# A fused audio tower on one core: rounding of the gated row moved to ScalarE, small scales to GpSimd, and three reorderings

## What was changed

ScalarE gets a stage of its own that does the two roundings of the gated row (two activations with Copy, with scale and bias) behind the copy of the transposed probabilities. GpSimd gets two stages: the scales of the hidden products (two small products, with prepared factors) and the output's scale. VectorE loses these; its reciprocal of the variance becomes a stage of its own that stands behind the small operations of the row's scale, and the router's maximum now stands ahead of the gating of the heads. On TensorE pv0 moves from behind ffn_out to just behind the scores.

```diff
@@ TensorE
-                          (probs_turn, 4), (router_mm, 6), (scores1, 3), (yq_turn, 2),
-                          (gated_turn, 5), (ffn_out, 2), (pv0, 1), (pv1, 4), (project1, 5),
+                          (probs_turn, 4), (router_mm, 6), (scores1, 3), (pv0, 1),
+                          (yq_turn, 2), (gated_turn, 5), (ffn_out, 2), (pv1, 4), (project1, 5),
                           (xq_turn, 1), (v1, 3)], NT)
@@ ScalarE
-                act.wait_ge(sem("scales"), t + 1)
+                act.wait_ge(sem("scales"), 2 * (t + 1))
+            def round_y(t):
+                act.wait_ge(sem("y_scale"), t + 1)
+                act.activation(yz, yz, ACT.Copy, scale=small[0:ROWS, 20:21], bias=ROUND)\
+                    .then_inc(sem("y_rounded"), 1)
+                act.wait_ge(sem("y_rounded"), t + 1)
+                at_least(act, sem("yq_turned"), t)
+                act.activation(yq, yz, ACT.Copy, bias=-ROUND).then_inc(sem("yq"), 1)
-                          (probsT_copy, 4), (yqT_copy, 2), (outT_copy, 5), (softmax_exp, 3),
+                          (probsT_copy, 4), (round_y, 2), (yqT_copy, 2), (outT_copy, 5), (softmax_exp, 3),
@@ VectorE, once ahead of the pipelines
+            link(v.tensor_scalar(UP_GATE[:, 0:1], S_IN, 1.0 / 127, None, ALU.mult))
+            link(v.tensor_scalar(UP_GATE[:, 1:2], S_IN, -1.0 / 127, None, ALU.mult))
+            link(v.tensor_scalar(OUT_127, S_OUT, 1.0 / 127, None, ALU.mult))
@@ VectorE, pipeline
-            def hidden_scales(t):
-                link(v.tensor_scalar(s(11), s(8), S_IN[0:ROWS, :], 1.0 / 127, ALU.mult, ALU.mult))
-                v.tensor_tensor(s(13), s(11), s(11), ALU.mult)
-                v.tensor_scalar(s(12), s(11), -1.0, None, ALU.mult).then_inc(sem("scales"), 1)
             def quantise_y(t):
                 ...
                 link(v.reciprocal(s(19), s(18)))
-                link(v.tensor_scalar(s(20), s(19), s(29), 127.0, ALU.mult, ALU.mult))
-                link(v.tensor_scalar(yz, yz, s(20), ROUND, ALU.mult, ALU.add))
-                at_least(v, sem("yq_turned"), t)
-                v.tensor_scalar(yq, yz, ROUND, None, ALU.subtract).then_inc(sem("yq"), 1)
-                link(v.tensor_scalar(s(21), s(18), S_OUT[0:ROWS, :], 1.0 / 127, ALU.mult, ALU.mult))
+                v.tensor_scalar(s(20), s(19), s(29), 127.0, ALU.mult, ALU.mult).then_inc(sem("y_scale"), 1)
             def add_ffn_norm(t):
+                v.wait_ge(sem("out_scale"), t + 1)
             def variance(t):
                 ...
+            def inverse_variance(t):
                 v.wait_ge(sem("var64"), t + 1)
                 v.reciprocal(ivar64[:, :], var64[:, :]).then_inc(sem("ivar"), 1)
-            pipeline(v, [(silu, 2), (variance, 5), (quantise_y, 2), (gate_heads, 5),
-                          (router_max, 6), (row_max, 3), (add_attn0, 1), (quantise, 1),
-                          (hidden_scales, 1), (router_prob, 6), (product, 4), (first_shift, 0),
+            pipeline(v, [(silu, 2), (variance, 5), (quantise_y, 2), (inverse_variance, 5),
+                          (router_max, 6), (gate_heads, 5), (row_max, 3), (add_attn0, 1), (quantise, 1),
+                          (router_prob, 6), (product, 4), (first_shift, 0),
                           (add_ffn_norm, 2), (first_signs, 0), (mean_heads, 4),
                           (add_attn1_norm, 5)], NT)
@@ GpSimd
+            def hidden_scales(t):
+                g.wait_ge(sem("xq"), t + 1)
+                g.tensor_tensor(small[0:ROWS, 11:13], small[0:ROWS, 8:9].to_broadcast([ROWS, 2]),
+                                UP_GATE[0:ROWS, :], ALU.mult).then_inc(sem("scales"), 1)
+                g.wait_ge(sem("scales"), 2 * t + 1)
+                g.tensor_tensor(small[0:ROWS, 13:14], small[0:ROWS, 11:12], small[0:ROWS, 11:12], ALU.mult)\
+                    .then_inc(sem("scales"), 1)
+            def out_scale(t):
+                g.wait_ge(sem("y_scale"), t + 1)
+                at_least(g, sem("h2"), t)
+                g.tensor_tensor(small[0:ROWS, 21:22], small[0:ROWS, 18:19], OUT_127[0:ROWS, :], ALU.mult)\
+                    .then_inc(sem("out_scale"), 1)
-            pipeline(g, [(powers("y", 28), 2), (scale_squares, 5), (powers("quant", 26), 1),
-                          (powers("x2", 30), 2), (add_bias, 2), (deviation, 4),
-                          (powers("h3", 32, 2), 5), (residual, 5)], NT)
+            pipeline(g, [(powers("y", 28), 2), (scale_squares, 5), (out_scale, 2),
+                          (powers("quant", 26), 1), (hidden_scales, 1), (powers("x2", 30), 2),
+                          (add_bias, 2), (deviation, 4), (powers("h3", 32, 2), 5),
+                          (residual, 5)], NT)
```

More of the change, by code:

```diff
@@ L353, in build @@
         W_MEAN = scal[:, 28:29]
+        UP_GATE, OUT_127 = scal[:, 29:31], scal[:, 31:32]
         @block.sync
@@ L1177, in quantise @@
                 v.tensor_scalar(xq, xz, ROUND, None, ALU.subtract).then_inc(sem("xq"), 1)
-            def hidden_scales(t):
-                s = lambda a: small[0:ROWS, a:a + 1]
-                link = chain(v, "scales_step", t, 1)
-                link(v.tensor_scalar(s(11), s(8), S_IN[0:ROWS, :], 1.0 / 127, ALU.mult, ALU.mult))
-                v.tensor_tensor(s(13), s(11), s(11), ALU.mult)
-                v.tensor_scalar(s(12), s(11), -1.0, None, ALU.mult).then_inc(sem("scales"), 1)
             def silu(t):
                 s = lambda a: small[0:ROWS, a:a + 1]
-                link = chain(v, "y_step", t, 6, own=1)
+                link = chain(v, "y_step", t, 3, own=1)
                 v.wait_ge(sem("up"), t + 1)
@@ L1206, in quantise_y @@
                 s = lambda a: small[0:ROWS, a:a + 1]
-                link = chain(v, "y_step", t, 6, first=1, own=5)
+                link = chain(v, "y_step", t, 3, first=1, own=2)
                 v.wait_ge(sem("ymax"), t + 1)
```

## The program it belongs to

```python
def activation_quant(x):
    scale = 127.0 / jnp.maximum(jnp.max(jnp.abs(x), axis=-1, keepdims=True), EPS_Q)
    return jnp.clip(jnp.round(x * scale), -128, 127) / scale
def bitlinear(x, w, g):            # x quantised, w ternary
    x_norm = rmsnorm(x, g)
    ...
h = bitlinear(x, w_in, g_in)       # 192 -> 2 x 512
up, gate = jnp.split(h, 2, axis=-1)
y = jax.nn.silu(gate) * up
return bitlinear(y, w_out, g_out)  # 512 -> 192
...
# layer 1 attention, 12 heads of 64
product = jnp.einsum('bhij,bhjd->bhid', attn, v)
mean = jnp.mean(product, axis=1, keepdims=True)
variance = jnp.var(product, axis=1, ddof=1, keepdims=True)
log_probs = -0.5 * (LOG2PI + jnp.log(variance) - 0.5 * (product - mean) ** 2 / variance)
log_probs = jnp.sum(log_probs, axis=-1) - jnp.sum(jnp.log(jnp.sqrt(variance)), axis=-1)
out = jnp.einsum('bhij,bhjd->bhid', log_probs[..., None] * attn, v)
```

## The kernel as it stood

| | us |
|---|---|
| median of 3 runs (lowest to highest) | 669.82 (669.46 to 672.21) |
| the profiled execution: its time / its span | 671.33 / 669.5 |
| PE busy in the span | 485.1 (72%) |
| DVE | 396.7 (59%) |
| ACT | 305.9 (46%) |
| POOL | 168.8 (25%) |

### Profiler output for the unedited kernel

How to read it: one execution, slowest core, us unless ns; L and a number is a source line. 1 busy time by engine, 2 the same in 40 slices (tenths; PEclk the granted TensorE clock), 3 DMA queues, 4 the chain that set the end, 5 groups by cost and what they waited for, 6 DMA issues and landing times.

```text
span 669.5 us, 11420 instructions
## 1 busy us (share of the span) xinstructions
PE 485.1 (72%) x3655; PEld 393.0 (59%) x3656; DVE 396.7 (59%) x948; ACT 305.9 (46%) x690; POOL 168.8 (25%) x186
## 2 busy tenths in 40 slices
PE   5943332276789878778898878877641499999994
PEld 1423221154577666666766756656531488999994
DVE  3378995455786898898878987764336311111110
ACT  2555653235464456466455655634010243434440
POOL 1010000011223233233143242132111233444441
PEclk9985555577988999999799999997555699999998
DMA  8300000000000000000000000076624522200000
GB/s 221 127 2 0 0 0 0 0 1 1 1 1 0 15 1 15 13 0 13 13 0 13 0 13 15 1 297 261 248 96 154 197 60 60 58 15 0 0 1 0
DMA packets 8043, 32.11 MB, mean 48 GB/s; under 512 B 2747, under 2 KB 5361, under 8 KB 6766
## 3 DMA queue, kind: packets, MB, share of 16 engines
q1 hardware_dynamic: 4878, 27.62, 11.8%
q0 software_dynamic: 3136, 4.13, 2.3%
HBM read 31.14 MB, written 5.68 MB: 55 GB/s over the span
## 4 chain that ended last, share of the span: by engine, by line
PE 36%; DVE 33%; issue 12%; POOL 7%; ACT 6%; DMA 4%; DVEq 1%; ACTq 0%; SPq 0%; POOLq 0%
PE bank L759 8%; PE bank L743 5%; POOL small L1416 3%; PE bank L748 3%; DVE var L1269 3%; PE bank L456 3%; PE bank L610 2%; DVE big L1213 2%; DVE rowmax L1240 2%; DMA w_mem<-rows_dram,slot_i 2%; POOL heads_mem L1453 2%; ACT big L776 2%; PE bank L600 2%; DVE factor L1278 2%; DVE mean L1262 2%
## 5 line engine op out<-in xcount | busy, mean ns | idle before, releaser
L776 ACT ACTIVATE big<-bank 125x500 f32<-125x500 f32 (+10 forms) x223 | 104.9, 514 | 190.3 <-PE bank L632 40.9
L1416 POOL TENSOR_TENSOR small<-small,cst 125x1 f32<-125x1 f32 (+1 forms) x52 | 38.2, 736 | 219.6 <-DVE small L1167 92.8
L1403 DVE SCALAR_TENSOR_TENSOR w_mem<-bank,w_mem 128x192 f32<-128x192 f32 x28 | 11.7, 418 | 105.1 <-PE bank L759 105.1
L759 PE MATMUL bank<-big,w_mem 128*128 x336 | 61.8, 334 | 0.0
L982 ACT ACTIVATE w_mem<-bank 128x384 f32<-128x384 f32 x56 | 24.4, 488 | 74.1 <-PE bank L748 73.9
L759 PEld LDWEIGHTS bank<-big,w_mem 128*128 128x128 f32 x336 | 53.9, 190 | 3.3
L1477 POOL DMA_INDIRECT w_mem<-rows_dram,slot_i x28 | 28.9, 1031 | 76.9 <-DVE w_mem L1403 64.8
L610 PE MATMUL bank<-big 125*125 125x65 f32 x312 | 45.8, 315 | 2.8 <-ACT big L776 2.8
L610 PEld LDWEIGHTS bank<-big 125*125 125x125 f32 x312 | 44.2, 230 | 3.9 <-issue 3.5
L949 ACT ACTIVATE big<-bank,nmax 125x125 f32<-125x125 f32 x156 | 41.4, 397 | 9.3 <-DVE nmax L1243 9.1
L535 PE MATMUL bank<-big,w_mem 128*128 128x125 f32 x312 | 39.9, 286 | 6.6 <-ACT big L776 6.6
(11 more groups left out here) (258 smaller groups left out, 999.5 us busy)
## 6 DMA issues: line engine op xcount, KB each, us to landing
big<-in_experts SPq DMA_DIRECT2D x8, 2304.0 KB, 10.1
rows_dram<-row SPq DMA_DIRECT2D x13, 219.7 KB
w_mem<-in_w_qkv SPq DMA_DIRECT2D x1, 1728.0 KB, 13.6
big<-in_w_in SPq DMA_DIRECT2D x1, 768.0 KB, 8.7
big<-in_frames SPq DMA_DIRECT2D x4, 156.2 KB
cst<-in_consts SPq DMA_DIRECT2D x1, 597.5 KB, 4.8
wo<-in_w_out SPq DMA_DIRECT2D x1, 576.0 KB, 13.9
w_mem<-rows_dram,slot_i POOLq DMA_INDIRECT x28, 2.2
```

Source lines behind the costliest of these rows:

```text
L759: mm = pe.matmul(bank[5 + p % 2][:, 0:DIM], hidT[p % 2][:, at * SLOTS:(at + 1) * SLOTS], big[:, bass.ds(own + (FF + REST + f * DIM), DIM)] ...
L776: return act.activation(out_, in_, ACT.Copy)
L1416: g.tensor_tensor(small[0:ROWS, a + n:a + 2 * n], small[0:ROWS, a:a + n], C("minus_half", ROWS)[:, 0:n], ALU.pow)\
```

## Measured

Run time went down by 2.7%.

The kernel after takes 654.97 us (median of 4 runs, 652.37 to 658.26), the kernel before 671.02 us (median of 4, 669.46 to 677.18): a ratio of 0.973, 95% interval 0.9683 to 0.9776, so 16 us or 2.7% faster. The forecast was 662 us.

The account below looks back on a forecast made before the run. The prediction took VectorE, with GpSimd's three tensor operations in its chain, to bound the roughly 25.4 us step. Gains of 0.7 to 0.9 us in about 10 full steps, 7 to 9 us, gave 662 us, between 657.5 and 666.5.

Parts of the forecast that it names:

- VectorE sets the pace, so work taken off it shows: Full step: VectorE, busy 22.18 us of 25, sets the pace; the change takes nearly 3 us a step off it.
- the warning that not all the room is gained: Full step: of nearly 3 us taken off VectorE, part is lost because the factor's sum must wait for GpSimd's product.
- The reciprocal starts 0.60 us later, so the factor's sum gains only 0.2 us: Gated row: the later reciprocal delays GpSimd's product, so the factor's sum starts at about 376.1 instead of 376.29.
- The router's maximum in the idle time gives 0.5 us: VectorE: the router's maximum fills the idle time, so the row maximum follows at once, 0.5 us more.
- The small scales give 0.1 to 0.2 us, bounded by the router's exponential: Before L1252's reciprocal: 0.3 us of small scales go, but ScalarE's router exponential leaves only 0.1 to 0.2 us.
- the step was put at 0.7 to 0.9 us: Sum of the gains in each of about 10 full steps, 7 to 9 us in all.
- The filling steps have slack and give little: Steps filling the pipeline: they have slack, so the change gains little there; no size given.
- The later transpose of the rounded row could push TensorE and cost 0.5 us a step, 675 us: TensorE: later transpose pushes gated_turn, pv1, project1; ScalarE's extra work delays exponentials; 0.5 us a step net; slower given 0.03.

## Afterwards

### Why the prediction was right on the direction and too small in size

The change brought 16 us (671.02 to 654.97 us, ratio 0.973) where 8 were forecast (662 us, range 657.5 to 666.5). There are two causes, both shown by runs, in the steps that they change; how the 16 us divide between them is known only for one profiled pair of executions, which differs by 13.9 us.

**The main cause: a shorter full step on the chain of VectorE and GpSimd.** A step in which TensorE's granted clock stays at 1.00 takes 24.19 us in place of 25.46, 1.27 us less. In the profiled pair the nine steps behind the fourth row maximum are 12.41 us shorter, some 9.7 of them by this and 2.7 because one step of before was lengthened by a stretch at half clock. Most of the 1.27 us are the two roundings of the gated row: with them alone moved to ScalarE in the kernel before, the step took 24.65 us (0.81 less) and the kernel 662.91 us, where the kernel before took 674.05 us on the same chip (ratio 0.9828). Put back on VectorE in the kernel after, they made the step 25.15 us; the kernel then took 677.9 us, as half-clock stretches lengthened five of its steps, by some 14 us together. The rest of the step: with the small scales put back the step took 24.42 us, with TensorE's order put back 24.39, with VectorE's order put back about 24.27. These differences depend on each other and don't simply add.

**The second cause: the filling of the pipeline.** With TensorE's first product (pv0) alone moved behind the scores in the kernel before, the full step stayed at 25.45 us and the first row maximum came 4.1 us earlier; the kernel took 663.25 us in place of 671.15 on the same chip (ratio 0.9904). These 7.9 us are more than the 4.1, and the rest of the difference lies in part in steps that half-clock stretches lengthened less. With that order alone put back in the kernel after, the first row maximum came 6.0 us later and the kernel took 661.18 us. That kernel's one profiled execution still ended with the span of the kernel after (655.5 and 655.6 us), as TensorE spent less time at half clock in it, so how much of the totals the filling carries stays open.

Point by point:

- *VectorE sets the pace, so work taken off it shows.* Right, and so was the warning that not all the room is gained: VectorE's busy time fell by 2.62 us a step, the step by 1.27.
- *The reciprocal starts 0.60 us later, so the factor's sum gains only 0.2 us.* The mechanism was right (VectorE now waits 1.63 us there for GpSimd's product), the size was not: it gained 0.43 us. The delay to GpSimd's product was 0.44 us and not 0.60: the first of the three small operations starts at 361.92, 0.08 us before the variance's sum ends at 362.00, and the reciprocal 0.48 us behind that end, where before it started 0.03 us behind. The hand-over from GpSimd took 0.04 us, not 0.1.
- *The router's maximum in the idle time gives 0.5 us.* Measured 0.59 us. It pays for the reciprocal's delay above: with both orders put back together the step grew by only 0.05 to 0.11 us.
- *The small scales give 0.1 to 0.2 us, bounded by the router's exponential.* Measured 0.25 us, or 0.23 with the scales put back alone. The bound itself is there: the exponential's sum ends at 348.38 and VectorE's rounding of x at the same 348.38. Before it had ended at 384.50, 0.29 us ahead of the reciprocal that needs it, so nearly all of the scales' time could be gained.
- Together the step was put at 0.7 to 0.9 us and is 1.27; the terms themselves add to 0.8 to 0.9. The three were each taken too small, by 0.2, 0.1 and 0.1 us, some 4 us over ten steps.
- *The filling steps have slack and give little.* This step failed. The engines do have slack there, but the chain through them has not: VectorE idled 3.57 us for a product that needed nothing of what TensorE did ahead of it. Moving that product made the filling step 14.54 us long in place of 19.38, and the first row maximum came 3.62 us earlier in the whole change. The rows that the prediction rests on are all of the full step. So of the 8 us that the forecast fell short by, some 3.6 are the filling, put at next to nothing, and some 4 the undersized terms of the full step (estimates, worked out from the one profiled pair).
- *The later transpose of the rounded row could push TensorE and cost 0.5 us a step, 675 us.* It didn't: turned and copied later, it was still in time, and the second attention's product (pv1) started 11.45 us behind the gated row's first product, before 11.89.

TensorE's clock is no cause of the gain as a whole: the mean granted clock from 146 to 440 us was 0.94, before 0.95. But each stretch at half clock lengthens a step by some 2 to 5 us, and where they fall differs between the kernels, so the totals cannot be divided to better than a few us.

### What to carry to other kernels

Read the filling of a software pipeline separately: there every engine looks idle, yet an item that needs nothing and stands behind one that waits lengthens the chain. Here moving it left the full step as it was (25.45 against 25.46 us). In the full step, follow what starts once the removed work is gone, with the time by which each follower trailed its input before: that bounds the gain. Here it was 0.91 us for the factor's sum, of which 0.43 were gained (a new delay ahead of its input took the rest), and 0.29 for the reciprocal behind the router's exponential, of which 0.25 were gained. Judge a tenth of a microsecond per step by the distance between equal instructions in undisturbed steps, not by medians of the whole.

### What the hardware showed that was not expected

**A rounding of 0.49 us took 1.66 us beside GpSimd.** VectorE's first rounding (125x512, float32, SBUF to SBUF) took 1.66 us in the full step of before, and its end at 375.67 lies close behind that of GpSimd's product, 375.38. In the filling of before, with GpSimd idle, it took 0.49 us; and 0.49 us in the full step too, when it was put ahead of GpSimd's product in the kernel after. It took 1.66 us in all ten steps of before in which the product runs beside it, and 0.49 in the three in which it does not. So about 1.2 us of it were waiting. The second, to bfloat16, took 0.43 us in both. The Trainium skill, page "SBUF — State Buffer", section "Who interferes with whom", says that VectorE's two-port modes, which a `tensor_scalar` can enter, and GpSimd share a port pair by an exclusive lock, and that the one which issues second blocks fully. The trace agrees in that GpSimd's product started first (373.57 against 374.01) and the rounding was the one held up. It ended 0.29 us behind the product, though, less than the 0.49 us that it takes alone, so the trace doesn't show it blocked up to the product's very end. So moving this work to ScalarE freed more of VectorE's time than its own length, and so did moving it in time.

**TensorE's clock can undo a gain.** With the roundings back on VectorE in the new order, the undisturbed step was 0.31 us shorter than before and the kernel 0.7% slower. The rows of that kernel in 2 us stretches ahead of one fall of TensorE's clock (first PE's busy us, then PEld, DVE, ACT, POOL and the clock):

```profile
278.00:280.00 2.00, 1.11 (x17) 0.94 (x14) 1.93 (x4) 0.59 (x1) 0.00 (x0) 1.00 0.00 0
280.00:282.00 2.00, 1.23 (x11) 1.07 (x11) 1.97 (x4) 0.91 (x3) 0.00 (x0) 1.00 0.00 0
282.00:284.00 2.00, 2.00 (x13) 2.00 (x14) 1.59 (x6) 2.00 (x9) 0.65 (x1) 0.68 0.00 0
284.00:286.00 2.00, 2.00 (x12) 2.00 (x11) 1.34 (x6) 1.40 (x7) 0.39 (x2) 0.50 0.00 0
```

Such stretches in the kernel after, ahead of the second attention's product (pv1), where the clock stayed:

```profile
218.00:220.00 2.00, 1.89 (x22) 1.31 (x23) 0.57 (x1) 1.52 (x3) 1.54 (x2) 1.00 0.02 4
220.00:222.00 2.00, 1.81 (x28) 1.52 (x25) 1.93 (x4) 0.46 (x1) 0.00 (x0) 1.00 0.03 8
222.00:224.00 2.00, 1.29 (x14) 1.13 (x12) 1.82 (x4) 1.42 (x5) 0.00 (x0) 1.00 0.00 0
224.00:226.00 2.00, 2.00 (x20) 2.00 (x20) 1.62 (x7) 2.00 (x9) 0.66 (x1) 1.00 0.00 0
```

In the first the clock fell to 0.50, the lower of its two levels (1.2 GHz), behind two stretches of 1.11 and 1.23 us busy of 2, when the matmuls came densely again; in the second it stayed at 1.00 (2.4 GHz) behind 1.81 and 1.29. But this doesn't part the falls from the rest. The kernel before had 1.51 and 1.09 ahead of its fall at 326 us, 2.60 us in 4, and the same 2.60 us one step later without any fall:

```profile
350.00:352.00 2.00, 1.70 (x28) 1.41 (x26) 1.90 (x5) 0.26 (x1) 0.00 (x0) 1.00 0.00 0
352.00:354.00 2.00, 0.90 (x9) 0.90 (x10) 1.78 (x6) 0.33 (x2) 0.00 (x0) 1.00 0.00 0
354.00:356.00 2.00, 2.00 (x26) 1.95 (x25) 1.81 (x4) 1.28 (x4) 0.00 (x0) 1.00 0.00 0
```

So the lull ahead of the second attention's product (pv1) isn't shown to be the cause of the falls, and why this one kernel drew so many more of them stays open, as no run changed the lull alone.
